# Normalising later batches beside heads, turned chunks leaving their bank at once, a new opening order, and values' high halves on ScalarE

**Profile.** One profiled execution on the slowest core, in us unless ns is written; L12 is line 12 of the kernel. 1 busy time (PEld: TensorE's weight loads), 2 busy tenths in 40 slices (PEclk: granted clock), 3 DMA queues, 4 the chain that ended last, 5 costly groups with the idle time before them and its releaser, 6 DMA issues. The chain is left out here.

```text
span 2171.7 us, 63039 instructions
## 1 busy us (share of the span) xinstructions
PE 2010.2 (93%) x25468; PEld 1367.3 (63%) x25468; DVE 1615.2 (74%) x3115; ACT 1472.5 (68%) x1835; POOL 1421.1 (65%) x803
## 2 busy tenths in 40 slices
PE   2799999999999999999999999999999998589997
PEld 2266666667666666667666666676666665567675
DVE  7677777777778888777788887777888874745554
ACT  4277777776677777766777777767777777156664
POOL 3078888884688877865877788748878877023232
PEclk9699999999999999999999999999999999789999
DMA  5122222222222222222222222222222221271110
GB/s 167 37 53 53 53 54 63 53 55 59 68 58 54 53 53 53 59 54 70 53 58 63 54 53 53 49 71 54 62 54 54 53 62 28 94 302 37 44 44 27
DMA packets 127505, 137.92 MB, mean 64 GB/s; under 512 B 45538, under 2 KB 92310, under 8 KB 126070
## 3 DMA queue, kind: packets, MB, share of 16 engines
q1 hardware_dynamic: 123477, 124.49, 22.3%
q0 software_dynamic: 3744, 9.39, 1.4%
HBM read 53.06 MB, written 26.15 MB: 36 GB/s over the span
## 5 line engine op out<-in xcount | busy, mean ns | idle before, releaser
L708 POOL TENSOR_TENSOR probs_split<-probs,probs_split 128x1024 f16<-128x1024 f32 x576 | 1222.8, 2136 | 363.2 <-ACT probs_split L793 362.1
L786 ACT ACTIVATE probs<-score 128x1024 f32<-128x1024 f32 (+1 forms) x640 | 655.9, 1025 | 397.4 <-PE score L1076 386.8
L931 DVE TENSOR_REDUCE max_parts<-aux 128x1 f32<-128x512 f32 x1024 | 683.1, 688 | 101.7 <-PE aux L1076 93.5
L793 ACT ACTIVATE probs_split<-score 128x1024 f16<-128x1024 f32 (+1 forms) x640 | 652.0, 1019 | 0.0
L1172 PE MATMUL acc<-values,probs_split 128*128 128x65 f16 x5120 | 554.7, 193 | 8.2 <-POOL probs_split L708 8.0
L1176 PE MATMUL acc<-values,probs_split 128*128 128x64 f16 x4608 | 519.8, 194 | 0.0
L1177 PE MATMUL acc<-values,probs_split 128*128 128x65 f16 x4608 | 517.6, 192 | 0.0
L1172 PEld LDWEIGHTS acc<-values,probs_split 128*128 128x128 f16 x5120 | 464.0, 97 | 64.5 <-POOL probs_split L708 11.7
L1076 PE MATMUL score<-q_both,k_high 128*128 128x512 f16 (+1 forms) x1280 | 485.7, 379 | 10.6 <-DMA q_max<-max_row 7.8
L1076 PE MATMUL aux<-k_high,q_both 128*128 128x512 f16 (+1 forms) x1536 | 461.9, 335 | 33.0 <-DVE values L927 20.6
L1076 PE MATMUL score<-q_max,k_low 65*128 65x512 f16 (+1 forms) x1280 | 488.6, 382 | 0.0
(11 more groups left out here) (170 smaller groups left out, 2242.7 us busy)
## 6 DMA issues: line engine op xcount, KB each, us to landing
k_high<-raw SPq DMA_DIRECT2D x128, 147.2 KB, 2.5
q_both<-raw SPq DMA_DIRECT2D x128, 128.0 KB, 2.5
piece_in<-in_L_ffn_W SPq DMA_DIRECT2D x64, 256.0 KB, 3.1
halves<-piece_out SPq DMA_DIRECT2D x128, 128.0 KB, 2.4
k_low<-raw SPq DMA_DIRECT2D x64, 147.2 KB, 2.4
q_max<-raw SPq DMA_DIRECT2D x64, 128.0 KB, 2.5
w<-halves SPq DMA_DIRECT2D x16, 512.0 KB
w<-halves SPq DMA_DIRECT2D x8, 1024.0 KB
```

The lines of the kernel that those rows point to most:

```text
L708: nc.gpsimd.tensor_tensor(out=low[0:r, :], in0=prob(h, j)[0:r, :], in1=high[0:r, :], op=ALU.subtract)\
L786: nc.scalar.activation(prob(h, j)[0:r, :], score[j % 2][0:r, :], ACT.Exp, scale=SCALE)\
L793: nc.scalar.activation(halves(h, j)[0][0:r, :], score[j % 2][0:r, :], ACT.Exp, scale=SCALE)\
L931: nc.vector.tensor_reduce(max_parts[g % 2][:, t, c:c + 1], bank[:, :], AX.X, ALU.max)\
```

**Timings so far.**

| what | value |
|---|---|
| time, median of 3 | 2175.25 us (2172.24 to 2176.8) |
| the profiled execution | 2173.39 us; its span in the trace 2171.7 us, mean granted TensorE clock 0.975 |
| PE (TensorE) busy | 2010.2 us, 93% |
| DVE (VectorE) busy | 1615.2 us, 74% |
| ACT (ScalarE) busy | 1472.5 us, 68% |
| POOL (GpSimd) busy | 1421.1 us, 65% |

**Reference program.**

```python
# x [4,1024,256], ctx [4,154,256]; 16 heads of 64, 8 experts of 1024 hidden units; everything is float32
def xattn(x, latents):                       # called as xattn(ctx, layernorm(x))
    kv_rows = layer_norm(x) * ln_m_g + ln_m_b          # the context's 154 rows of a batch
    lat = layer_norm(latents) * ln_l_g + ln_l_b        # the 1024 token rows of a batch, normalised a second time
    q = lat @ Wq
    k, v = split(concat([kv_rows, lat], axis=1) @ Wkv)  # 1178 keys a batch
    attn = softmax(q @ k.T / 8)              # per batch and head
    return (attn @ v) @ Wout
x = x + xattn(ctx, layernorm(x))
# mixture of experts, top 1 of 8, on layernorm(x): x + silu(z @ W1[e] + b1[e]) @ W2[e] + b2[e], weighted by its gate
```

**Patch.** Only the context and batch 0 are normalised, turned and split ahead of the heads. For batches 1 to 3 the opening takes statistics alone. Their rows are loaded (again, for batches 2 and 3) into a buffer that shares the columns' space. ScalarE normalises a row tile a step in heads 1 and 4 of the batch before (8 tiles). In heads 2, 3, 12 and 13 of that batch a new chunk "z" turns 4 tiles into one auxiliary bank, in the second slot of step 6, which was empty; VectorE takes it out in one operation with gain and bias, ScalarE casts the high half, GpSimd subtracts the low half. The opening's loads, its ScalarE, VectorE and GpSimd work and the chunk order are rearranged: head 0's maxima come right behind its queries and keys, and what concerns head 1 and the first values is interleaved with the first three tiles of scores. The low halves of the weights are made first for four heads, and for the rest later. In all heads the cast of the values' high half moves from VectorE to ScalarE, between the two exponentials of its step.

```diff
+NORMALISED_BESIDE = (1, 4)
+TURNED_BESIDE = (2, 3, 12, 13)
+Z_PLACE = (6, 1)
+Z_NORM_STEP = 4
+def normalised_beside(h):
+    b, n = h // H + 1, h % H
+    return (b, NORMALISED_BESIDE.index(n)) if b < B and n in NORMALISED_BESIDE else None
+def turned_beside(h):
+    b, n = h // H + 1, h % H
+    return (b, TURNED_BESIDE.index(n) // KD, TURNED_BESIDE.index(n) % KD) if b < B and n in TURNED_BESIDE else None
...
+    if turned_beside(h):
+        made[Z_PLACE[0]][Z_PLACE[1]] = ("z", *turned_beside(h))
...
-BEFORE = [("qk", 0, c) for c in range(QK)] + [("v", 0, g) for g in range(len(VALUE_TILES))] + \
-    [("qk", 1, c) for c in range(QK)] + maxima(0, MAXIMA) + [("tail", 0, i) for i in range(len(MAX_TAILS))] + \
-    maxima(1, MAXIMA[:2]) + [("turn", 0)] + maxima(1, MAXIMA[2:FIRST])
+BEFORE = [("qk", 0, c) for c in range(QK)] + maxima(0, MAXIMA) + [("tail", 0, i) for i in range(len(MAX_TAILS))] + \
+    [("turn", 0)]
+VALUES0 = [("v", 0, g) for g in range(len(VALUE_TILES))]
+BETWEEN = [[("qk", 1, 0), ("qk", 1, 1)], [("qk", 1, 2)] + VALUES0[:2], VALUES0[2:] + maxima(1, MAXIMA[:3]),
+           maxima(1, MAXIMA[3:FIRST])]
...
         @block.sync
+            sp.dma_start(x_stage[1], x_rows[0]).then_inc(x_loaded[0], 16)
...
+            for i in range(2):
+                load_weight(i)
+            sp.dma_start(x_next, x_rows[1]).then_inc(x_loaded[1], 16)
+            load_weight(2)
...
+            for b in range(2, B):
+                sp.wait_ge(z_turned, 2 * (b - 1))
+                sp.dma_start(x_stage[b % 2], x_rows[b]).then_inc(x_loaded[b], 16)
...
+                if h % H == 0 and 2 <= h // H + 1 < B:
+                    sp.dma_start(x_next, x_rows[h // H + 1]).then_inc(x_again, 16)
...
         @block.gpsimd
+            for i in range(3):
+                weight_low(i, slice(0, SOON))
+            pool.wait_ge(z_low, 4)
+            for i in range(3):
+                weight_low(i, slice(SOON, H))
+            weight_low(3, None)
...
+                if turned_beside(h):
+                    b, i, k = turned_beside(h)
+                    pool.wait_ge(zn_high, z_number(b, i, k) + 1)
+                    nc.gpsimd.tensor_tensor(out=zx[1][:, k, z_columns(b, i)], in0=x_both[:, :],
+                                            in1=zx[0][:, k, z_columns(b, i)], op=ALU.subtract).then_inc(zn_low, 1)
...
         @block.scalar
             act.wait_ge(ones_ready, 1)
             root(0)
+            weight_high(0)
+            root(1)
+            weight_high(1)
             act.wait_ge(ln_ready, 1)
+            affine(0)
+            affine(1)
+            root(2)
+            root(3)
+            weight_high(2)
+            root(4)
+            nc.scalar.activation(std[:, 0, 0:1], eps_col[:, :], ACT.Exp)
+            weight_high(3)
+            def normalise_next(b, t):
+                if t == 0:
+                    act.wait_ge(inverse_ready, b)
+                    if b >= 2:
+                        act.wait_ge(x_again, 16 * (b - 1))
+                nc.scalar.activation(x_next[:, t, :], x_next[:, t, :], ACT.Identity, scale=rstd[:, b + 1, t:t + 1],
+                                     bias=shift[:, b, t:t + 1]).then_inc(x_normal, 1)
+            def next_high(chunk):
+                _, b, i, k = chunk
+                act.wait_ge(aux_done, NUMBER[chunk] + 1)
+                nc.scalar.activation(zx[0][:, k, z_columns(b, i)], x_both[:, :], ACT.Copy).then_inc(zn_high, 1)
...
+            def value_high(chunk):
+                _, pair, g = chunk
+                act.wait_ge(aux_full, NUMBER[chunk] + 1)
+                if g == 0:
+                    at_least(act, av_done, 2 * JT * 2 * (pair - 1))
+                nc.scalar.activation(value_half(pair, g, 0), value_bank(bank_of(chunk), g), ACT.Copy).then_inc(values_high, 1)
             def head(h):
                 for j in range(JT):
                     of, jj = tile_ahead(h, j)
                     if of < HEADS:
                         exponent(of, jj)
+                    for chunk in BESIDE[h][j]:
+                        if chunk and chunk[0] == "v":
+                            value_high(chunk)
+                    if of < HEADS:
                         high_half(of, jj)
+                    if turned_beside(h) and j == Z_PLACE[0]:
+                        next_high(("z", *turned_beside(h)))
+                    if normalised_beside(h) and 0 <= j - Z_NORM_STEP < NT // 2:
+                        b, i = normalised_beside(h)
+                        normalise_next(b, i * (NT // 2) + j - Z_NORM_STEP)
...
         @block.vector
+            statistics(0)
+            dve.wait_ge(ln_turned, 1)
+            nc.vector.tensor_copy(ln_cols[:, :], aux[0][:, 0:8]).then_inc(ln_ready, 1)
+            statistics(1)
+            normalise(0)
+            normalise(1)
+            statistics(2)
+            split(0)
...
+            split(1)
+            statistics(3)
...
                 elif kind == "v":
                     dve.wait_ge(aux_full, number + 1)
-                    if chunk[2] == 0:
-                        at_least(dve, av_done, 2 * JT * 2 * (g - 1))
-                    nc.vector.tensor_copy(value_half(g, chunk[2], 0), value_bank(bank, chunk[2])).then_inc(values_high, 1)
                     dve.wait_ge(values_high, len(VALUE_TILES) * g + chunk[2] + 1)
...
+                elif kind == "z":
+                    _, b, i, k = chunk
+                    dve.wait_ge(aux_full, number + 1)
+                    at_least(dve, zn_low, z_number(b, i, k))
+                    nc.vector.tensor_scalar(x_both[:, :], bank[:, :], ln_cols[:, k:k + 1], ln_cols[:, KD + k:KD + k + 1],
+                                            ALU.mult, ALU.add).then_inc(aux_done, 1)
...
+            for chunk in BEFORE[:QK]:
+                consume(chunk)
+            statistics(4)
+            for chunk in BEFORE[QK:]:
+                consume(chunk)
...
         @block.tensor
             turn(x_stage[0], 0, C_HALVES)
-            for group in range(1, B + 1):
-                turn(x_stage[group % 2], group, X_HALVES)
-            pe.wait_ge(z_low, 2 * (B + 1))
-            pe.wait_ge(w_low, 3)
+            turn(x_stage[1], 1, X_HALVES)
+            pe.wait_ge(z_low, 3)
...
+                elif kind == "z":
+                    _, b, i, k = chunk
+                    pe.wait_ge(x_normal, (b - 1) * NT + (i + 1) * (NT // 2))
+                    for q in range(NT // 2):
+                        last = nc.tensor.transpose(bank[:, q * P:q * P + P],
+                                                   x_next[:, i * (NT // 2) + q, k * P:k * P + P], ident[:, :])
...
             for j in range(AHEAD):
                 for i in range(2):
                     scores(0, j, i)
+                for chunk in BETWEEN[j + 1]:
+                    produce(chunk)
             whole_program(head, put_out)
```

More of the change, by code:

```diff
@@ L55 @@
 HEADS = B * H
+SOON = 4
 MAX_TAILS = [(0, 1, 2), (3, 4, 5), (6, 7)]
@@ L170, in in_order @@
     yield from BEFORE
+    for chunks in BETWEEN:
+        yield from chunks
     for h in range(HEADS):
@@ L362, in attention @@
         att_rows = sb("att_rows", [P, NT, H, DH], F32)
-        att_cols = [[sb(f"att_cols{h}{i}", [P, INNER // P, P], F16) for i in range(2)] for h in range(2)]
+        att_turn = sb("att_cols", [P, 2, 2, INNER // P, P], F16)
+        att_cols = [[att_turn[:, h, i, :, :] for i in range(2)] for h in range(2)]
+        x_next = att_turn[:, :, :, :, :].rearrange("p a b k t -> p (a b k t)").bitcast(F32)\
+            .rearrange("p (t d) -> p t d", d=D)
         piece_in = sb("piece_in", [P, PIECE], F32)
         piece_out = [sb(f"piece_out{i}", [P, PIECE], F16) for i in range(2)]
-        x_res = [sb(f"x_res{i}", [P, D], F32) for i in range(2)]
+        x_both = sb("x_res", [P, 2 * D], F32)
+        x_res = [x_both[:, i * D:i * D + D] for i in range(2)]
         x2_keep = sb("x2_keep", [P, NT, D], F32)
@@ L371, in attention @@
         g_cols = [sb(f"g_cols{i}", [P, KD, P], F32) for i in range(2)]
[L372 to L375, removed]
+        stats = [sb(f"stats{i}", [P, NT, STATS], F32) for i in range(2)]
+        mean_var = sb("mean_var", [P, B + 1, NT, 2], F32)
+        std = sb("std", [P, B + 1, NT], F32)
+        rstd = sb("rstd", [P, B + 1, NT], F32)
+        shift = sb("shift", [P, B, NT], F32)
         eps_col = sb("eps_col", [P, 1], F32)
@@ L380, in attention @@
         w_stage = [staging[:, i * KD * N:(i + 1) * KD * N] for i in range(2)]
+        w_stage += [x2_keep[:, :, :].rearrange("p t d -> p (t d)"), w_stage[0]]
         x_stage = [staging[:, (i + 2) * KD * N:(i + 3) * KD * N].rearrange("p (t d) -> p t d", d=D) for i in range(2)]
@@ L391, in attention @@
         ln_ready = sem("ln_ready")
-        w_loaded = [sem(f"w_loaded{i}") for i in range(2)]
+        w_loaded = [sem(f"w_loaded{i}") for i in range(4)]
         w_high = sem("w_high")
         w_low = sem("w_low")
-        x_loaded = [sem(f"x_loaded{i}") for i in range(2)]
```

(146 more changed lines are left out.)

12 lines of the change are left out of this document (3 added, 9 removed).

**Effect.** Change in run time: -2.3%.

The changed kernel takes 2125.16 us (median; 2123.29 to 2125.79), against 2174.84 us of the kernel before beside it: 49.7 us less, ratio 0.9771, 95% interval 0.9754 to 0.9788. The profiled execution took 2125.33 us, its span is 2123.6 us with a mean granted clock of 0.983. The forecast was 2161 us, 2149 to 2174 us.

What follows compares the result with a forecast made beforehand. TensorE was taken to set the pace in the heads, not in the opening. 2175 - 35 (opening) + 11 (transposes) + 9 (cast) = 2160 us, plus 1 us for odd waits: 2161 us, 2149 to 2174 us 8 times in 10.

Steps and rivals of the forecast that it cites:

- The opening: Before the heads: first product at 27 to 30 us, scores near 60, first weighing about 79 us; 35 us gained.
- three groups of 9.5 us and some order: In the opening: three of five normalising groups removed, about 9.5 us each; first product no longer waits for all weights.
- The transposes beside the heads: In the heads: 48 added transposes take 11 us, nearly all on TensorE's path, as sixteen took 3.66 us at full clock.
- ScalarE had room for its added work: In the heads: VectorE, ScalarE and GpSimd have room for the work added to them; no time charged.
- The cast on ScalarE: In the heads: the values' cast waits for its step's first exponential, 1.02 us long, delaying VectorE and step 5's bank; 9 us added.
- TensorE's 59 waits for VectorE's work on the values: At step 5's chunk, which must leave its bank: TensorE already waited there 59 times, 20.6 us in all.
- odd waits: Around the new chunks in the heads: 1 us added to the forecast time.

**Why the prediction had the side right and missed the time.**

**The main cause of the outcome.** The kernel is 49.7 us faster because TensorE, which sets the pace of all 64 heads, comes to its first weighing of values 39.2 us earlier (74.7 against 113.9 us), and because the heads, which took on the work for it, did not get longer but 9.9 us shorter (1715.8 against 1725.7 us).

**The opening** was forecast as 35 us and gave 39.2. The first product was put at 27 to 30 us and came at 26.6; the first scores near 60 and came at 59.2. The 4 us are in the last piece: 19 us were allowed from there to the first weighing, and it took 15.6. The clock has a part in this length: TensorE made the same piece, about 100 matmuls, in 15.2 us at a granted clock of 1.00 (cast back on VectorE), in 15.6 us at 0.98 (the changed kernel), in 17.7 us at 0.81 (nothing normalised beside the heads) and in 19.3 us at 0.74 (the weights' low halves made whole).

**What of the opening's gain came from where** was put too simply, as three groups of 9.5 us and some order. With these three groups, their statistics and loads included, left out of the old kernel the first weighing came 23.8 us earlier, because the first product then waited for the low half of the values' weights until 40.5 us, 4.8 us after its batch had been split (35.7 us). The other 15.4 us come from the rearrangement, which also took that wait away. Of it, the chunk order gives nothing: with the chunks put back in their old order the first weighing is at 74.6 us. Low halves for four heads first are worth more: with them made whole the first weighing came 8.5 us later. Some 7 us, shared by the values' weights, the loads, the order of ScalarE's work and the start on half a batch, were not taken apart.

**The transposes beside the heads: 11 us forecast, and this term was mis-sized.** The price, 0.23 us for one, was taken from 16 transposes of the opening that took 3.66 us, as if they ran at full rate. They start 0.21 to 0.22 us apart there, and 0.11 us apart in the heads, where a turned chunk of four adds 0.43 us where it stands, 12 chunks 5.2 us. With nothing normalised, turned or split beside the heads the changed kernel took 3.8 us less. These 3.8 us are a net: the forecast that ScalarE had room for its added work missed here, as its normalisation of 0.60 us ahead of the exponential costs 0.38 us in each of six heads, 2.3 us, and some 3 us come back as shorter waits in step 7. With the cast on VectorE the work cost nothing that can be seen: heads of 1723.2 us with it, and 1723.2 us in the old kernel with the three batches left out. There TensorE had been waiting in step 7 for VectorE's queue, and the time spent on the transposes came out of that wait: in the heads that turn a chunk the time from step 5's first weighing to step 6's was 0.44 us longer, and that from step 7's to step 8's 0.44 us shorter.

**The cast on ScalarE: 9 us lost were forecast, and this step failed.** It held that the cast would come late on ScalarE, behind the exponential, and hold TensorE up. The half that was foreseen is there: in step 5 ScalarE comes to the cast only after its exponential, and odd heads wait 0.38 us more; with the cast alone moved in the old kernel that is 9.0 us over all heads. But values pass a bank in step 7 too, and there the forecast saw no gain. It read TensorE's 59 waits for VectorE's work on the values (20.6 us) as waits of step 5. By the trace 42 of them (16.6 us) stand there and 17 (4.0 us) in step 7, all of these in even heads; after the change all 61 stand in step 5 (29.4 us) and none in step 7. In step 7 VectorE was in a subtraction of 1.22 us and had a maximum of 0.69 us to take when the value products were finished, and the cast of 0.55 us stood behind them, in the way of the bank that TensorE needed next. On ScalarE it runs beside the maximum, and step 7 gets 0.4 us shorter in even heads of the first batch and 0.3 us in odd ones. With the cast put back on VectorE the changed kernel took 2132.3 us, 7.1 us more; with the cast alone moved in the old kernel it took 2165.5 us, 9.1 us less. The trace agrees with the Trainium skill, "Perfetto Trace Analysis", section "Optimizing Scalar/DVE Operations", that moving work from VectorE to ScalarE may make sense, although the page speaks of a saturated VectorE and this one was busy 358 of 445 us: it was its queue at one moment that counted, not its share.

**The sum.** The heads were forecast 20 us longer and were 9.9 us shorter; that is 30 of the 36 us by which the time was missed, the opening 4, the rest 1 us forecast for odd waits and what differs between spans and times. Of the 9.9 us, 7.4 are the cast. The other 2.5 us, for which the forecast had no term, are already there in the kernel with the cast back on VectorE and in the old one with three batches left out; TensorE's waits for the transfer of the row of maxima fell from 7.8 to 2.9 us and 1.0 us in these. In the old kernel with the batches left out step 6 got 6.4 us shorter over all heads and step 7, where part of such a wait comes back, 3.9 us longer, which is the 2.5 us. Why the waits fell was not tried.

**What to carry to other kernels.**

When an operation moves from one engine to another, look at every place where it stands, and ask at each what is ahead of it in the old queue and in the new one: here one place lost 10.9 us and the other gained 15.3 us. The same holds for work added to an engine with room: 0.60 us on ScalarE, busy 324 of 445 us, held TensorE up by 0.38 us because it stood ahead of the exponential. Take the price of an operation from rows of the stretch it moves to, not from the stretch it leaves. Work added to the engine that sets the pace can be free where that engine waits for another a little later, as 48 transposes were here with the cast on VectorE.

**What the runs showed of the hardware that was not expected.**

A VectorE operation can last as long as the GpSimd operation beside it. With the weights' low halves made whole, two normalisations of 0.40 us took 4.14 and 4.15 us beside subtractions of 4.1 to 4.2 us. In the kernel before one took 3.83 us, and in the changed one, beside subtractions of 1.15 us, the longest of 13 took 1.27 us. By the Trainium skill, "SBUF — State Buffer", section "Who interferes with whom", the two engines share a pair of ports as an exclusive lock, which a VectorE operation in one of its two-port modes or a GpSimd one holds for a whole instruction; the trace agrees in the lengths, and no run shows the mode. Cutting the GpSimd operation by four was thus worth 5.3 us at the first product.

The row of the granted clock did not tell TensorE's rate everywhere in the opening. From 20 to 30 us of after it reads 1.00 (the first record of the clock in that trace is at 32.4 us), but 12 products of 512 columns took 5.30 us from 26.57 us on, 0.42 us apart, as in the stretch from 102 us of before, whose granted clock is 0.50, against 0.22 us apart in the heads. The same holds for the transposes whose price was taken too high: they stand at 36.4 us of before, ahead of its first record at 39.9 us. The Trainium skill, "TensorE: Matmul & The Clock Gate", section "Part 1: The HAM clock gate (the "warmup" mystery)", describes a TensorE that starts at the lower of its two rates, 1.2 of 2.4 GHz; the spacing agrees, the recorded row did not show it.
